# Stacking q and k for a three-product attention score: six transfers per tile become four

## The chip, the core and the metric

The kernel runs on one core of a Trainium2 chip. The metric is the device time of one execution in microseconds (us). Engines that matter here: PE (TensorE, matrix products), DVE (VectorE), ACT (ScalarE), POOL (GpSimd) and SP (SyncE), which here does nothing but issue transfers. Transfers are carried out by 16 DMA engines that all read from one queue which SP fills in order. Two on-chip memories appear: SBUF (128 partitions, the working memory) and PSUM (where PE writes).

## What is computed

One transformer layer on x of shape 4 x 256 x 512: a layer norm with a learned shift and scale, attention with 32 heads of 16 dimensions, a gated residual, a second layer norm, and a feed-forward part with a router over 16 low-rank experts, again gated. The part that the change touches is the score of the attention:

```
qkv = hidden_states @ w_attn + b_attn
q, k, v = jnp.split(qkv, 3, axis=-1)
scores = jnp.einsum('bqhd,bkhd->bhqk', q, k) * SCALE
bias = slopes[:, None, None] * rel[None, :, :]
scores = jnp.where(causal[None, None], scores + bias[None], -jnp.inf)
attn = jax.nn.softmax(scores, axis=-1)
out = jnp.einsum('bhqk,bkhd->bqhd', attn, v).reshape(B, S, HIDDEN)
```

All of it is float32 in the reference. The kernel gets its accuracy by splitting a value into a high part (rounded to the format that PE multiplies fast) and a low part (the rest), and adding three products: high with high, low with high, high with low.

## The kernel before

**Stages.** Work runs batch by batch (b = 0 to 3). For each b the projections of q and k are made in four tiles of eight heads (tile t, in the order 0, 2, 3, 1). A tile's product (`qk_tile`, PE) lies in PSUM with q in columns 0 to 255 and k in columns 256 to 511. ACT adds the bias and writes the high parts (`qk_high`, L636); DVE subtracts these from the sum and writes the low parts (`qk_low`, L920). Both write a small staging buffer `qk`, with one slot for every second tile.

**The stack.** PE wants the three products of one head in a single pass. So each head has three blocks of 16 rows: in `qs` q high, q low, q high; in `ks` k high, k high, k low. Above them lie rows for the position bias, written once at the start by POOL (L473) and ACT (L603), and two rows for the negative maximum, which come later. In the staging buffer a tile has its 128 (dimension, head) pairs on 128 partitions; in the stack the 16 dimensions lie on 16 partitions and the eight heads side by side. The move is made by transfers that SP issues in `stack` (L336): six per tile, each of 128 pieces of 1 KB (256 numbers), to 16 partitions. There are 16 such stacks, 96 transfers.

**Who waits for a stack.** The scores of a tile (`scores`, `both_scores`, L1360 and L1367 on PE) wait until all transfers of the tile have landed (semaphore `stack_in`). `qk_high` of the tile after the next also waits for it, since it overwrites the slot. When the scores of a half of the heads have their maximum (DVE L938, L942), the negative maximum is transposed (PE L1440), copied out (ACT L664) and written into the stack by four small transfers (`shift`, L348, `qs<-mT`); the transposed scores that go into the softmax (L1373, L1379) wait for these.

**What sets the order.** Every engine's program is written out by hand; SP's list of `stack`, `shift`, loads of weights and of x (`load_mod`, `load_x`, `ffn_weight`) and gate rows (`spread_gate`, L319) stands in L385 to L444. SP issues strictly in this order and waits where a step's data isn't there. The transfers of one queue begin in the order of issue.

Other users of the buffers that change: `idle_r` (products on zeros at the start), `hparts` (the staging buffer is used again for the second layer norm's output once the last stacks have landed), and `oparts` (the stacks are used again for the experts' part).

Of the kernel before, what the change touches and what calls it, by code (L numbers as in the profile page):

```python
# [12 lines left out]
F32 = mybir.dt.float32  # L13
F32R = mybir.dt.float32r
# [6 lines left out]
P = 128  # L21
B, S, D = 4, 256, 512
H, DH = 32, 16
E, R = 16, 64
QT = S // P
KC = D // P
EC = E * R // P
HT = P // DH
# [17 lines left out]
ROWS = 64  # L46
# [7 lines left out]
def group(g):  # L54

    return TILE_ORDER[g // 2], GH * (g % 2)
# [32 lines left out]
def build(nc, x, w_qk, w_v, b_qk, b_v, w_proj, b_proj, w_base, b_base, w_ar, w_b, c_t, w_mod,  # L89
          sel, ident, ident16, causal, row_terms, iota, gate_rows, out):  # L90
    with ExitStack() as ctx:
        def sb(name, shape, dt=F32):
            return ctx.enter_context(nc.sbuf_tensor(name, shape, dt))

        def sem(name):
            return ctx.enter_context(nc.semaphore(name))
# [5 lines left out]
        nb = EC * D  # L102
# [3 lines left out]
        wp2 = sb("wp2", [P, 2, KC, D], F32R)  # L106
        war2 = sb("war2", [P, 2, KC, AR], F32R)

        qs = sb("qs", [P, H // 2, S], F32R)
        ks = sb("ks", [P, H // 2, S], F32R)  # L110

        xs = sb("xs", [P, B * QT, D])
        arena = sb("arena", [P, 10 * 1024])
# [21 lines left out]
        proj_stage = arena[:, 5120:7168].rearrange("p (c n) -> p c n", c=KC)  # L135
        hT = [sb(f"hT{p}", [P, KC * S], F32R) for p in range(2)]
        hf = [sb(f"hf{i}", [P, 2 * S]) for i in range(2)]
        qk = [sb(f"qk{p}", [P, 2, 2 * S], F32R) for p in range(2)]
        aT = [sb(f"aT{p}", [P, KC * S], F32R) for p in range(2)]
        gate = [sb(f"gate{i}", [P, D]) for i in range(2)]  # L140
        gbias = sb("gbias", [P, D])
# [9 lines left out]
        sc = sb("sc", [P, KC, P // KC])  # L151
        mod_part = hf
        idle_s = gates[:, 0:D // 2].bitcast(BF16)
        idle_r = qk[0][:, 0, 0:S]
        gtmp = [hf[i][0:64, :] for i in range(2)]
        sel_s = sb("sel_s", [P, B])
        idn = sb("idn", [P, P])
# [47 lines left out]
        stack_in = [sem(f"stack_in{t}") for t in range(NT)]  # L205
# [18 lines left out]
        def filled(eng, *key):  # L224

            eng.wait_ge(work_full, WORK[key] + 1)
            return work[:, WORK[key] % 2, :]

        def bank_free(*key):
            return work_free[WORK[key] % 2]  # L230

        def read_out(eng, *key):

            eng.wait_ge(work_free[WORK[key] % 2], WORK[key] // 2 + 1)
# [9 lines left out]


        def hparts(n):
            bufs = hT if n < B or n % 2 == 0 else [qk[0][:, :, :].rearrange("p a n -> p (a n)"),
                                                   qk[1][:, :, :].rearrange("p a n -> p (a n)")]
            return [t[:, :].rearrange("p (c q) -> p c q", c=KC) for t in bufs]

        def gate_k(k):

# [6 lines left out]
        aparts = [t[:, :].rearrange("p (c q) -> p c q", c=KC) for t in aT]  # L259

        def oparts(b):
            st = qs if b % 2 == 0 else ks
            return [st[:, p * EC:(p + 1) * EC, :] for p in range(2)]


        chunks = []
        for o, t in enumerate(TILE_ORDER):
            parts = [wq[p][:, :, 2 * P * t:2 * P * (t + 1)] for p in range(2)]
# [5 lines left out]
        for i in range(EC + KC):  # L274
            dst = wbase if i < KC else wb
# [8 lines left out]
        def _(sp):  # L284
# [36 lines left out]
            def stack(b, t):  # L321

                slot = TILE_ORDER.index(t) % 2
                hp, i0 = t // 2, HT * (t % 2)
                read_out(sp, "QK", b, t)
                if b == 0:
                    if i0 == 0:
                        sp.wait_ge(rows_low, 2)
                    else:
                        sp.wait_ge(rows_high, 1)  # L330
                else:
                    sp.wait_ge(st_done, NG * (b - 1) + 2 * (TILE_ORDER.index(t) + 1))
                for dst, at, parts in ((qs, 0, (0, 1, 0)), (ks, S, (0, 0, 1))):
                    for r, p in enumerate(parts):
                        row = ROWS * hp + DH * r
                        sp.dma_start(dst[row:row + DH, i0:i0 + HT, :].bitcast(F32),  # L336
                                     qk[p][:, slot, at:at + S].bitcast(F32)).then_inc(stack_in[t], 16)

            def shift(b, u):

# [256 lines left out]
        def _(act):  # L597
# [3 lines left out]
            for j, dst in enumerate((qs, ks)):  # L601
                for i in range(HT, 2 * HT):
                    ins = act.activation(dst[:, i, :], by_pos[:, j, :], ACT.Identity, bias=by_head[:, j, i:i + 1])  # L603
# [25 lines left out]
            def qk_high(b, t):  # L629
                o = TILE_ORDER.index(t)  # L630
                prev = TILE_ORDER[(o + 2) % 4]
                if o >= 2 or b:
                    act.wait_ge(stack_in[prev], 96 * (b + (o >= 2)))
                w = filled(act, "QK", b, t)
                for j in range(2):
                    ins = act.activation(qk[0][:, o % 2, j * S:(j + 1) * S], w[:, j * S:(j + 1) * S],  # L636
                                         ACT.Identity, bias=bias_qk[:, NT * j + t:NT * j + t + 1])
                ins.then_inc(qk_hi, 1)

# [218 lines left out]
        def _(dve):  # L858
            step = [0]

            def link(ins):

                step[0] += 1
                ins.then_inc(dve_step, 1)
                dve.wait_ge(dve_step, step[0])
# [33 lines left out]
            def split_h(n, i):  # L899

                read_out(dve, "T", n, i)
                hi, lo = [p[:, 2 * i:2 * i + 2, :].rearrange("p c q -> p (c q)") for p in hparts(n)]
                if 0 < n <= B:
                    dve.wait_ge(work_full, WORK["V", n - 1, QT - 1] + 1)
                elif n == B + 1:
                    dve.wait_ge(stack_in[3], 96 * B)
                    dve.wait_ge(stack_in[1], 96 * B)
                elif n > B + 1:
                    dve.wait_ge(base_done, n - B - 1)
                    dve.wait_ge(work_full, WORK["RX", n - B - 2] + 1)  # L910
                link(dve.tensor_copy(hi, hf[i][:, :]))
                dve.tensor_tensor(lo, hf[i][:, :], hi.bitcast(F32), ALU.subtract).then_inc(h_split, 1)

            def qk_low(b, t):
                o = TILE_ORDER.index(t)
                w = filled(dve, "QK", b, t)
                dve.wait_ge(qk_hi, NT * b + o + 1)
                for j in range(2):
                    at = slice(j * S, (j + 1) * S)
                    ins = dve.scalar_tensor_tensor(out=qk[1][:, o % 2, at], in0=w[:, at],  # L920
                                                   scalar=bias_qk[:, NT * j + t:NT * j + t + 1],
                                                   in1=qk[0][:, o % 2, at].bitcast(F32),
                                                   op0=ALU.add, op1=ALU.subtract)
                ins.then_inc(bank_free("QK", b, t), 1)

# [352 lines left out]
        def _(pe):  # L1278
# [57 lines left out]
            def score_masks(b, g):  # L1336

                n = NG * b + g
                s_ = s_bank(n)
                if n > GH:  # L1340
                    pe.wait_ge(max_done, n)
                elif n >= 2:
                    pe.wait_ge(max_done, n - 1)
                late = s_[:, 0:GH * S].rearrange("p (h k) -> p h k", h=GH)
                for a in range(2):
                    pe.matmul(late[:, 2 * a:2 * a + 2, P:S], idn16[:, :],
                              mask[:, :].unsqueeze(1).broadcast_to([P, 2, P]), start=True, stop=False,
                              skip_group_check=True)
# [7 lines left out]
            def late_scores(b, g, l):  # L1356

                rows, i0 = head_rows(g, ROW_SHIFT)
                s_ = s_bank(NG * b + g)
                return pe.matmul(s_[:, l * S:(l + 1) * S], qs[rows, i0 + l, P:S], ks[rows, i0 + l, :],  # L1360
                                 start=False, stop=True, skip_group_check=True)
# [8 lines left out]
            def first_keys(g, l):  # L1370

                rows, i0 = head_rows(g, ROWS)
                return pe.matmul(score[:, 1, l * S:(l + 1) * S], ks[rows, i0 + l, 0:P], qs[rows, i0 + l, :],  # L1373
                                 start=True, stop=True)
# [7 lines left out]
            def scores(b, g):  # L1382

                score_masks(b, g)
                pe.wait_ge(stack_in[group(g)[0]], 96 * (b + 1))
                for l in range(GH):
                    late_scores(b, g, l)
                    m = early_scores(b, g, l)
                m.then_inc(s_done, 1)
# [10 lines left out]
            def both_scores(b, g):  # L1400

                nb, ng = (b, g + GH) if g < GH else (b + 1, g - GH)
                score_masks(nb, ng)
                pe.wait_ge(stack_in[group(ng)[0]], 96 * (nb + 1))
                if b or g:
                    pe.wait_ge(exp_done, NG * b + g)
                else:
                    pe.wait_ge(max_done, GH)
                pe.wait_ge(shift_in[group(g)[0] % 2], 64 * (b + 1))
                for l in range(GH):  # L1410
                    late_scores(nb, ng, l)
                    first_keys(g, l)
                    ms = early_scores(nb, ng, l)
                    mt = second_keys(g, l)
                ms.then_inc(s_done, 1)
                mt.then_inc(st_done, 1)
# [465 lines left out]
```

## Time and profile before

| | before |
|---|---|
| median of 3 runs | 341.11 us (339.72 to 343.63) |
| the profiled execution, its own time | 343.41 us |
| its span, first to last instruction | 341.7 us |
| mean granted clock of PE | 0.967 |
| busy: PE, DVE, ACT, POOL | 310.4, 231.5, 126.8, 116.2 us |
| transfers of the stacks | 96 of 128 KB, 12.6 MB of the 34.45 MB that all transfers move |

A row of a profile names a line of the kernel (L336), the engine, and what is written from what (`qs<-qk`). SPq is SP issuing a transfer; "DMA qs<-mT" is the time from an issue to the landing. "Busy" of PE counts pipelined products and is no measure of how near to its peak it is; the clock is given as a share of full speed.

### The profile page before, as it was taken

How to read it: one execution, taken by the hardware profiler on the slowest of the kernel's cores; microseconds unless marked ns; L12 is line 12 of the kernel's file. 1: busy time of each engine (PE TensorE's matmuls, PEld its weight loads, DVE VectorE, ACT ScalarE, POOL GpSimd, SP SyncE). 2: the span in 40 equal slices, each digit the busy share in tenths (PEclk: the TensorE clock that was granted, in tenths of full speed). 3: DMA queues.
4: the chain of work that ended last, by engine and by line, in shares of the span. 5: the costliest groups of instructions: out<-in, count | busy, mean ns of one | idle time of the engine just before them, and what ended most of it. 6: DMA issues, size and time to landing. Idle time of an engine off the chain costs nothing.

```text
span 341.7 us, 6399 instructions
## 1 busy us (share of the span) xinstructions
PE 310.4 (91%) x2383; PEld 236.6 (69%) x2384; DVE 231.5 (68%) x631; ACT 126.8 (37%) x207; POOL 116.2 (34%) x131
## 2 busy tenths in 40 slices
PE   8898796797899999999999996998998999999995
PEld 3487641476687786886786874866766788788883
DVE  1567399656486775676982778788759887857532
ACT  7363105153253263362553531474653302220200
POOL 6312000112231257430304417453538053914700
PEclk9899998879999999999999999699999999999998
DMA  6999999609947177076153695312300000030201
GB/s 227 398 348 116 117 240 166 233 3 190 154 91 95 38 92 98 3 111 80 33 62 62 82 147 60 123 33 66 128 29 32 33 0 32 33 92 1 94 31 61
DMA packets 24750, 34.45 MB, mean 101 GB/s; under 512 B 3464, under 2 KB 16392, under 8 KB 24464
## 3 DMA queue, kind: packets, MB, share of 16 engines
q1 hardware_dynamic: 24720, 34.05, 48.3%
q8 instruction: 19, 0.31, 0.4%
q14 instruction: 11, 0.09, 0.1%
HBM read 19.08 MB, written 2.11 MB: 62 GB/s over the span
## 4 chain that ended last, share of the span: by engine, by line
PE 68%; DVE 12%; DMA 8%; SPq 5%; issue 4%; ACT 2%; DVEq 0%; ACTq 0%
PE work L1292 8%; PE work L1294 6%; PE work L1293 6%; PE score L1292 6%; PE score L1294 6%; PE score L1293 6%; PE work L1431 6%; PE score L1360 6%; SPq L336 3%; DMA qs<-mT 3%; DVE smax L938 3%; DMA xs<-in_x 3%; DMA ks<-qk 3%; PE work L1451 2%; DVE score L942 2%
## 5 line engine op out<-in xcount | busy, mean ns | idle before, releaser
L519 POOL TENSOR_SCALAR_AFFINE_SELECT arena<-arena 128x512 f32<-128x512 f32 x64 | 39.9, 648 | 121.5 <-ACT arena L673 121.5
L673 ACT ACTIVATE arena<-score 128x1536 f32<-128x1536 f32 x32 | 46.5, 1454 | 42.8 <-PE score L1379 41.1
L938 DVE TENSOR_REDUCE smax<-score 128x4 f32<-128x1024 f32 x32 | 39.0, 1219 | 15.2 <-PE score L1367 15.2
L1360 PE MATMUL score<-ks,qs 52*128 52x256 f32 x128 | 35.9, 355 | 5.6 <-DMA qs<-mT 3.5
L1292 PE MATMUL work<-hT,W 128*128 128x256 f32 x128 | 39.1, 305 | 0.8 <-DVE W L897 0.8
L1293 PE MATMUL work<-hT,W 128*128 128x256 f32 x128 | 36.7, 287 | 0.0
L1294 PE MATMUL work<-hT,W 128*128 128x256 f32 x128 | 36.6, 286 | 0.0
L1373 PE MATMUL score<-qs,ks 64*128 64x256 f32 x128 | 35.9, 355 | 0.0
L1360 PEld LDWEIGHTS score<-ks,qs 52*128 52x128 f32 x128 | 24.7, 193 | 13.0 <-issue 10.3
L942 DVE CUSTOM_DVE_ANT_0 score<-score,mask 128x128 f32<-128x128 f32 x128 | 33.0, 319 | 0.0
L1379 PE MATMUL score<-qs,ks 64*128 64x128 f32 x128 | 28.8, 225 | 0.0
L1367 PE MATMUL score<-ks,qs 52*128 52x128 f32 x128 | 28.8, 225 | 0.0
L920 DVE SCALAR_TENSOR_TENSOR qk<-work,bias_qk,qk 128x256 fp32r<-128x256 f32 x32 | 14.0, 479 | 21.0 <-ACT qk L636 17.5
L1292 PEld LDWEIGHTS work<-hT,W 128*128 128x128 f32 x128 | 24.8, 194 | 3.0 <-DVE W L897 1.2
L648 ACT COPY arena<-work 128x256 f32<-128x256 f32 x32 | 11.9, 372 | 36.5 <-PE work L1431 36.5
L1373 PEld LDWEIGHTS score<-qs,ks 64*128 64x128 f32 x128 | 24.7, 193 | 0.9 <-issue 0.9
L1367 PEld LDWEIGHTS score<-ks,qs 52*128 52x128 f32 x128 | 25.1, 196 | 0.0
L1379 PEld LDWEIGHTS score<-qs,ks 64*128 64x128 f32 x128 | 25.1, 196 | 0.0
L1293 PEld LDWEIGHTS work<-hT,W 128*128 128x128 f32 x128 | 25.0, 195 | 0.0
L1294 PEld LDWEIGHTS work<-hT,W 128*128 128x128 f32 x128 | 25.0, 195 | 0.0
L636 ACT ACTIVATE qk<-work,bias_qk 128x256 fp32r<-128x256 f32 x32 | 13.4, 470 | 29.4 <-PE work L1294 17.8
L532 POOL TENSOR_TENSOR arena<-arena 128x1024 f32<-128x1024 f32 x8 | 16.0, 2016 | 21.6 <-DVE arena L1023 17.7
(165 smaller groups left out, 765.9 us busy)
## 6 DMA issues: line engine op xcount, KB each, us to landing
qs<-qk SPq DMA_DIRECT2D x48, 128.0 KB, 4.3
ks<-qk SPq DMA_DIRECT2D x48, 128.0 KB, 5.4
arena<-in_w_mod SPq DMA_DIRECT2D x4, 1024.0 KB, 7.2
xs<-in_x SPq DMA_DIRECT2D x4, 512.0 KB, 8.5
arena<-in_w_qk SPq DMA_DIRECT2D x4, 512.0 KB, 9.5
xs<-in_w_mod SPq DMA_DIRECT2D x2, 1024.0 KB, 9.8
gate<-gate_rows SPq DMA_DIRECT2D x8, 256.0 KB, 3.8
arena<-in_w_b SPq DMA_DIRECT2D x8, 256.0 KB, 2.8
```

What stands on the lines that cost most here:

```text
L519: ins = pool.affine_select(out=part, in_=part, compare_op=ALU.is_ge, fill=0.0, base=0, pattern=[[0, GH], [1, P]], channel_multiplier=-1)
L673: act.activation(probs[:, g % 2, :], score[:, 1, :], ACT.Exp, scale=SCORE_SCALE).then_inc(exp_done, 1)
L938: dve.tensor_reduce(smax[:, u, 1, col:col + GH], sc_[:, 0:GH * S].rearrange("p (h k) -> p h k", h=GH), AX_X, ALU.max)
L942: ins = dve.tensor_tensor_reduce(out=sc_[:, at:at + P], in0=sc_[:, at:at + P], in1=mask[:, :], scale=1.0, scalar=-3.0e38, op0=ALU.add, op1 ...
L1292: pe.matmul(dst, lhs[0], rhs[0], start=start, stop=False, **kw)
L1293: pe.matmul(dst, lhs[1], rhs[0], start=False, stop=False, **kw)
L1294: return pe.matmul(dst, lhs[0], rhs[1], start=False, stop=stop, **kw)
L1360: return pe.matmul(s_[:, l * S:(l + 1) * S], qs[rows, i0 + l, P:S], ks[rows, i0 + l, :], start=False, stop=True, skip_group_check=True)
L1367: return pe.matmul(s_[:, GH * S + l * P:GH * S + (l + 1) * P], qs[rows, i0 + l, 0:P], ks[rows, i0 + l, 0:P], start=True, stop=True)
L1373: return pe.matmul(score[:, 1, l * S:(l + 1) * S], ks[rows, i0 + l, 0:P], qs[rows, i0 + l, :], start=True, stop=True)
L1379: return pe.matmul(score[:, 1, GH * S + l * P:GH * S + (l + 1) * P], ks[rows, i0 + l, P:S], qs[rows, i0 + l, P:S], start=True, stop=True)
L1431: m = pe.matmul(w[VW * l:VW * (l + 1), kt * P:S], v[b % 2][:, kt, HT * t + j0 + l, :], rhs, start=(kt == 0), stop=(kt == QT - 1), skip_gro ...
```

## The change

`qs` and `ks` become one tensor `kq` in which k and q of a head lie side by side, so that the rows of one head are 2 KB long. The staging buffer becomes one tensor too, with four parts per slot in the order k low, q high, k high, q low. In that order "k high, q low" and "k low, q high" are each 2 KB in one run, and they are just the second and third row block of a head. A stack is now four transfers: k high and q high to row block 0 (pieces of 1 KB), then both blocks 1 and 2 with pieces of 2 KB, k and q in one. The bytes moved stay the same, 768 KB per stack. The semaphore counts follow (96 becomes 64). `hparts` and `oparts` take their space from the new tensors.

```
-        qs = sb("qs", [P, H // 2, S], F32R)
-        ks = sb("ks", [P, H // 2, S], F32R)
+        kq = sb("kq", [P, H // 2, 2, S], F32R)
+        ks, qs = kq[:, :, 0, :], kq[:, :, 1, :]
...
-        qk = [sb(f"qk{p}", [P, 2, 2 * S], F32R) for p in range(2)]
+        qk = sb("qk", [P, 2, 4 * S], F32R)
+        K_LOW, HIGH, K_HIGH, Q_LOW = 0, S, 2 * S, 3 * S
...
-                for dst, at, parts in ((qs, 0, (0, 1, 0)), (ks, S, (0, 0, 1))):
-                    for r, p in enumerate(parts):
-                        row = ROWS * hp + DH * r
-                        sp.dma_start(dst[row:row + DH, i0:i0 + HT, :].bitcast(F32),
-                                     qk[p][:, slot, at:at + S].bitcast(F32)).then_inc(stack_in[t], 16)
+                row = ROWS * hp
+                heads = slice(i0, i0 + HT)
+                for dst, at in ((ks, K_HIGH), (qs, HIGH)):
+                    sp.dma_start(dst[row:row + DH, heads, :].bitcast(F32),
+                                 qk[:, slot, at:at + S].bitcast(F32)).then_inc(stack_in[t], 16)
+                for r, at in ((1, K_HIGH), (2, K_LOW)):
+                    sp.dma_start(kq[row + DH * r:row + DH * (r + 1), heads, :, :].bitcast(F32),
+                                 qk[:, slot, at:at + 2 * S].bitcast(F32)).then_inc(stack_in[t], 16)
...
-                    ins = act.activation(qk[0][:, o % 2, j * S:(j + 1) * S], w[:, j * S:(j + 1) * S],
+                    ins = act.activation(qk[:, o % 2, HIGH + j * S:HIGH + (j + 1) * S], w[:, j * S:(j + 1) * S],
...
-                pe.wait_ge(stack_in[group(g)[0]], 96 * (b + 1))
+                pe.wait_ge(stack_in[group(g)[0]], 64 * (b + 1))
```

Only SP's list has other instructions than before; PE, ACT, DVE and POOL run the same instructions in the same order, with other addresses. The first place is SP's list in the opening, from the stacks of batch 0 (tiles 0, 2 and 3) over two loads of weights to the stack of tile 1. Before:

```order
L336 DMA qs<-qk 16x8x256 x3
L336 DMA ks<-qk 16x8x256 x3
L336 DMA qs<-qk 16x8x256 x3
L336 DMA ks<-qk 16x8x256 x3
L336 DMA qs<-qk 16x8x256 x3
L336 DMA ks<-qk 16x8x256 x3
L354 DMA arena<-in_w_proj 128x2048
L363 DMA xs<-in_w_mod 128x4x512
L336 DMA qs<-qk 16x8x256 x3
L336 DMA ks<-qk 16x8x256 x3
```

The same place after the change, on SP:

```order
L336 DMA kq<-qk 16x8x256 x2
L339 DMA kq<-qk 16x8x512 x2
L336 DMA kq<-qk 16x8x256 x2
L339 DMA kq<-qk 16x8x512 x2
L336 DMA kq<-qk 16x8x256 x2
L339 DMA kq<-qk 16x8x512 x2
L357 DMA arena<-in_w_proj 128x2048
L366 DMA xs<-in_w_mod 128x4x512
L336 DMA kq<-qk 16x8x256 x2
L339 DMA kq<-qk 16x8x512 x2
```

No step moves past another; three stacks ahead of the weight loads are 12 transfers in place of 18. The second place is SP's list around the last two stacks of batch 3 (tiles 3 and 1), with the gate rows between them and the shift (`qs<-mT`) behind. Before:

```order
L319 DMA gate<-gate_rows 128x512
L336 DMA qs<-qk 16x8x256 x3
L336 DMA ks<-qk 16x8x256 x3
L348 DMA qs<-mT 1x8x256 x4
L383 DMA arena<-in_w_base 128x512 x4
```

The same place after the change:

```order
L319 DMA gate<-gate_rows 128x512
L336 DMA kq<-qk 16x8x256 x2
L339 DMA kq<-qk 16x8x512 x2
L351 DMA kq<-mT 1x8x256 x4
L386 DMA arena<-in_w_base 128x512 x4
```

The shift stands behind four transfers where it stood behind six. The order of the row blocks within a stack is also another: before 0, 1, 2 (q) and 0, 1, 2 (k), now 0, 0, 1, 2, where the last two are twice as long.

## Rows read from the trace of the kernel before

**Rows 1.** The page's busy times and its 40 slices of 8.5 us
```profile
PE 310.4 (91%) x2383; PEld 236.6 (69%) x2384; DVE 231.5 (68%) x631; ACT 126.8 (37%) x207; POOL 116.2 (34%) x131
...
GB/s 227 398 348 116 117 240 166 233 3 190 154 91 95 38 92 98 3 111 80 33 62 62 82 147 60 123 33 66 128 29 32 33 0 32 33 92 1 94 31 61
```

**Rows 2.** The page's chain that ended last, shares of the span by engine
```profile
PE 68%; DVE 12%; DMA 8%; SPq 5%; issue 4%; ACT 2%; DVEq 0%; ACTq 0%
```

**Rows 3.** The chain in order of time: start us, us, what
```profile
25.77 0.65 SPq L336
...
32.97 8.75 DMA ks<-qk
41.74 0.85 ACT qk L636 x2
...
85.31 4.96 DMA qs<-mT
...
205.98 5.15 DMA qs<-mT
```

**Rows 4.** Who waited for whom: engine line, total us, times, longest us
```profile
ACT qk L636 <- DMA ks<-qk: 11.6, 2, 6.1
...
PE score L1360 <- DMA qs<-mT: 3.5, 2, 2.3
...
PE score L1360 <- DMA ks<-qk: 2.1, 2, 1.2
```

**Rows 5.** SP's issues in order of time: start us, us, line, what, count
```profile
25.77 1.95 SPq L336 DMA_DIRECT2D qs<-qk  x3
...
199.94 1.84 SPq L336 DMA_DIRECT2D qs<-qk  x3
...
203.84 2.76 SPq L348 DMA_DIRECT2D qs<-mT  x4
```

**Rows 6.** Line L336 asked at four single issues: issue, then its landing
```profile
L336 SPq DMA_DIRECT2D qs<-qk x1: 652/652/652, 25.8 to 25.8; - x1
DMA to landing us min/median/max: 3.5/3.5/3.5
...
L336 SPq DMA_DIRECT2D qs<-qk x1: 615/615/615, 168.2 to 168.2; - x1
DMA to landing us min/median/max: 3.3/3.3/3.3
...
L336 SPq DMA_DIRECT2D ks<-qk x1: 598/598/598, 171.4 to 171.4; - x1
DMA to landing us min/median/max: 5.4/5.4/5.4
...
L336 SPq DMA_DIRECT2D ks<-qk x1: 603/603/603, 186.7 to 186.7; - x1
DMA to landing us min/median/max: 5.5/5.5/5.5
```

**Rows 7.** DMA rate in 40 slices of 0.4 us, from 26 to 42 us
```profile
GB/s 26 26 79 230 151 205 164 118 136 123 102 100 105 97 136 123 100 156 105 115 146 102 133 123 102 154 108 102 95 105 100 151 108 151 133 92 102 102 102 118
```

**Rows 8.** DMA rate in 40 slices of 0.25 us, from 168.18 to 178.18 us
```profile
GB/s 0 0 0 0 0 164 250 144 188 250 148 156 123 102 139 143 115 111 94 98 98 106 90 107 160 119 115 82 45 0 0 66 0 0 0 0 0 0 0 0
```

**Rows 9.** PE's products in order of time, with the idle time before
```profile
84.01 0.86 PE L1431 MATMUL work<-arena 128*32 128x256 f32 x16 [1.61 <-DVE qk L920]
...
90.41 0.35 PE L1360 MATMUL score<-ks,qs 52*128 52x256 f32 x1 [1.17 <-DMA qs<-mT]
...
211.26 0.35 PE L1360 MATMUL score<-ks,qs 52*128 52x256 f32 x1 [2.34 <-DMA qs<-mT]
```

**Rows 10.** A stretch: length, busy PE, PEld, DVE, ACT, POOL, clock, DMA share, GB/s
```profile
213.30:220.10 6.80, 6.22 (x36) 5.66 (x37) 6.09 (x23) 3.12 (x3) 2.05 (x3) 0.50 0.46 154
```

**Rows 11.** The chain from 115 to 200 us: first scores of tile 2, batch 3
```profile
193.88 0.31 PE score L1360
```

**Rows 12.** POOL's last row of the opening, line L473: duration ns, start us
```profile
L473 POOL TENSOR_TENSOR ks<-arena x1: 3602/3602/3602, 7.3 to 7.3; 128x2048 fp32r<-128x2048 f32 x1
```

More of the change, by code:

```diff
@@ L153, in build @@
         idle_s = gates[:, 0:D // 2].bitcast(BF16)
-        idle_r = qk[0][:, 0, 0:S]
+        idle_r = qk[:, 0, 0:S]
         gtmp = [hf[i][0:64, :] for i in range(2)]
@@ L246, in hparts @@
         def hparts(n):
-            bufs = hT if n < B or n % 2 == 0 else [qk[0][:, :, :].rearrange("p a n -> p (a n)"),
-                                                   qk[1][:, :, :].rearrange("p a n -> p (a n)")]
-            return [t[:, :].rearrange("p (c q) -> p c q", c=KC) for t in bufs]
+            bufs = [t[:, :] for t in hT] if n < B or n % 2 == 0 else [qk[:, 0, :], qk[:, 1, :]]
+            return [t.rearrange("p (c q) -> p c q", c=KC) for t in bufs]
         def gate_k(k):
@@ L261, in oparts @@
         def oparts(b):
-            st = qs if b % 2 == 0 else ks
-            return [st[:, p * EC:(p + 1) * EC, :] for p in range(2)]
+            half_ = kq[:, b % 2 * EC:(b % 2 + 1) * EC, :, :].rearrange("p h j q -> p (h j) q")
+            return [half_[:, p * EC:(p + 1) * EC, :] for p in range(2)]
         chunks = []
@@ L632, in qk_high @@
                 if o >= 2 or b:
[L633 removed]
+                    act.wait_ge(stack_in[prev], 64 * (b + (o >= 2)))
                 w = filled(act, "QK", b, t)
                 for j in range(2):
[L636 removed]
+                    ins = act.activation(qk[:, o % 2, HIGH + j * S:HIGH + (j + 1) * S], w[:, j * S:(j + 1) * S],
                                          ACT.Identity, bias=bias_qk[:, NT * j + t:NT * j + t + 1])
@@ L905, in split_h @@
                 elif n == B + 1:
-                    dve.wait_ge(stack_in[3], 96 * B)
-                    dve.wait_ge(stack_in[1], 96 * B)
+                    dve.wait_ge(stack_in[3], 64 * B)
+                    dve.wait_ge(stack_in[1], 64 * B)
                 elif n > B + 1:
@@ L919, in qk_low @@
                     at = slice(j * S, (j + 1) * S)
-                    ins = dve.scalar_tensor_tensor(out=qk[1][:, o % 2, at], in0=w[:, at],
+                    low, hi = (K_LOW if j else Q_LOW), HIGH + j * S
+                    ins = dve.scalar_tensor_tensor(out=qk[:, o % 2, low:low + S], in0=w[:, at],
                                                    scalar=bias_qk[:, NT * j + t:NT * j + t + 1],
-                                                   in1=qk[0][:, o % 2, at].bitcast(F32),
+                                                   in1=qk[:, o % 2, hi:hi + S].bitcast(F32),
                                                    op0=ALU.add, op1=ALU.subtract)
@@ L1403, in both_scores @@
                 score_masks(nb, ng)
-                pe.wait_ge(stack_in[group(ng)[0]], 96 * (nb + 1))
+                pe.wait_ge(stack_in[group(ng)[0]], 64 * (nb + 1))
                 if b or g:
```

## The prediction, made blind

> **What bounds the kernel now.** I read the page first: PE is busy for 310 of 341.7 us [rows 1], and the chain that ended last runs on PE for 68% of the span, on transfers for 8% and on SP's issues for 5% [rows 2]. So PE sets the time, and what a stack costs is only what PE, or the engines that feed it, wait for one. Next the chain in order of time, to find these places. There are three. In the opening SP issues the two stacks of tiles 0 and 2 one behind the other from 25.77 us on; the twelfth transfer is issued at 32.97, lands 8.75 us later, and ACT's next high part starts at 41.74 [rows 3]. At 85.31 and at 205.98 us the last transfer of a shift is issued and lands after 4.96 and 5.15 us [rows 3]; PE stood idle for 1.17 and 2.34 us before the products that need it [rows 9]. The list of waits confirms that these are all: ACT waited twice for a stack, PE twice for a stack (both in the opening) and twice for a shift [rows 4]. The other stacks land in time; the tightest of these is tile 2 of batch 3, whose last transfer, issued at 186.7, lands after 5.5 us, at 192.2, and is first used at 193.88 [rows 6, 11].
>
> **What a stack spends its time on.** Two readings are possible: SP's issues (the chain names them), or the moving of the bytes. An issue takes 0.65 us with its gap (three in 1.95 us) [rows 5]. In the opening the first transfer lands 3.5 us after its issue at 25.77, at 29.3 [rows 5, 6], the twelfth at 41.72 [rows 3]. Eleven landings in 12.4 us are one in 1.13 us, while issues come every 0.65 us. So the queue grows, from 3.5 to 8.75 us, and the pace is that of the transfers: 131 KB in 1.13 us, 116 GB/s. A stack that has the queue for itself looks the same: first issue at 168.2, landed 3.3 us later at 171.5; last issue at 171.4, landed 5.4 us later at 176.8 [rows 6], five landings in 5.3 us.
>
> Is it pieces or bytes that set this pace? At the start of the lone stack, with the same pieces of 1 KB, slices of 250 GB/s stand, twice [rows 8]. So a piece of 1 KB doesn't cap the pace at 100; something fills up after about 300 KB, and then the rate is 90 to 110 GB/s with bumps to 140 and 160 [rows 8]; in the opening, after its first 2 us, 95 to 110 with bumps of 130 to 156 about every 1.2 us, that is one per transfer [rows 7]. All bytes of a transfer go to 16 partitions, where loads that write 128 partitions reach 398 GB/s in the second slice of the page [rows 1]. I take it that the writing to so few partitions is the limit, by bytes. The change leaves both the bytes and the 16 partitions as they are.
>
> **The change part by part.** *Two issues fewer per stack*: 2 x 0.65 = 1.3 us of SP's time, 16 times. It is covered by the queue: in the opening the last issue ends 8 us before its landing [rows 3]. Behind the stack at 199.94 stands the shift, issued from 203.84 on [rows 5]; it would go out at 202.5, but its transfers stand in the same queue behind the stack's bytes, and the two land together. If the cover were gone, the issues would be worth 1.3 us per stack on the path (a rival, below).
>
> *Pieces of 2 KB for 512 of the 768 KB*: call d the change in time from a stack's first issue to its last landing. Bounds from the rows: if each transfer kept its 1.13 us whatever its pieces, four in place of six would take 2.3 us less (d = -2.3). From the other side: the bumps come where one transfer ends and the next begins, which for a while writes to two row blocks. Blocks 0,1,2,0,1,2 become 0,0,1,2, so two such changes of rows per stack are lost. Were all bumps lost, the 786 KB would go at the 98 GB/s of the flat slices [rows 8], in 8.0 us rather than 6 x 1.13 = 6.8: d = +1.2. A bump in [rows 8] is two slices of 0.25 us with some 40 GB/s over 100, so 20 KB, worth 0.2 us. Two lost would be +0.4; fewer semaphore updates and longer pieces may give a part back, and I take d = +0.2, near the row of flat slices since bytes are the limit by my reading.
>
> *Everything else at nothing.* Products, high and low parts have the same shapes, only other addresses. POOL and ACT now write the bias rows into `kq` in runs of 1 KB; POOL's last ends at 7.3 + 3.6 = 10.9 us [rows 12], 15 us ahead of the first stack. The smallest margin among the other stacks is 1.7 us (192.2 to 193.88), which d = +1.2 wouldn't use up.
>
> **The sum.** The opening has two stacks on the path (2d). The shift at 85.31 lands behind one stack (d), the one at 205.98 behind two that follow each other in the queue (2d). Together 5d = +1.0 us, on 343.4 us for the profiled execution, 344.4. That execution lies 2.3 us over the median of the runs, 341.1; carried over to it, the forecast is 342.1, no change that can be measured. The clock doesn't move by this: PE's 1.61 us of idle at 82 to 84 us left it full, the 2.34 us ahead of 211.26 [rows 9] were followed by 6.8 us at half, 1.2 of 2.4 GHz [rows 10], and the change doesn't take these below the first or the 1.17 us at 90.41 above the second.
>
> **Rivals.** *Pieces set the pace (faster).* d = -2.3: 4.6 us in the opening, the 1.17 and 2.34 us of idle at 90.41 and 211.26 gone, and with the latter the half clock of [rows 10], where 6.8 us would need 3.4. Together -11.5, to 329.6. For it speaks that a landing comes every 1.13 us for every transfer alike; against it the slices of 250 GB/s with pieces of the same size. The Trainium skill (Perfetto Trace Analysis, DMA Optimizations) states the rule behind this rival, that transfers below 2 KB carry much overhead and are better merged into larger ones; it also says (DMA: Bandwidth & Descriptors, Why small descriptors are slow) that moves from SBUF to SBUF don't pay for small pieces. The rows as read above side with the second. Chance 0.08.
>
> *Issues set the pace (faster).* The chain's SP part is then real: 4 of 12 issues in the opening and 2 of 6 at 199.94 go, 6 x 0.65 = -3.9. The idle at 211.26 would shrink to 1.0, less than the 1.61 that left the clock full, and the 3.4 of half clock go too: -7.3, to 333.8. Against it stands the growing queue. Chance 0.06.
>
> *The order of the row blocks costs more (slower).* Transfers that write the same rows for longer keep the rate at the floor of the slices: d between +0.5 and +1.2, 5d = +2.5 to +6, so 343.6 to 347.1. For it speaks that every slice over 130 in [rows 7] stands near a change from one transfer to the next; against it that the last two transfers, with 512 of the 768 KB, still write other rows than their predecessors. It decides from d = 0.7 on, where 5d passes 1%. Chance 0.14.
>
> **From these to the numbers.** My own case, d from -0.4 (two semaphore rounds and some gaps saved) to +0.5, has 0.72 and gives 339.1 to 343.6 us. A measurement of this kernel can tell about 1%, 3.4 us, from no change. The faster rivals lie past that (0.14 together); of the slower one two thirds, 0.10; the rest, 0.76, is within. The range goes from 338 to 345.5: it leaves out the two faster rivals and the upper third of the slower one, 0.18 in all, and takes in some spread of the runs below my own case.
>
> **What would show it.** In the changed kernel: the last of a lone stack's four landings comes about as long after the first issue as before (8.6 us, from 168.2 to 176.8); SP's issues of a stack take 2.6 us and the landing of the last one is further from its issue than 5.4 us; the flat slices stay at 95 to 110 GB/s, packets of 2 KB or not; ACT's wait in the opening and PE's two waits for a shift are as long as now, within 1 us. I am wrong if the flat slices move by a fifth or more, if the landing of the lone stack moves by over 1 us, or if a place that waits for nothing now begins to wait for a stack.

## The result, and the profile after

The change makes the kernel slower. The median after is 349.44 us (346.05 to 355.52, 10 runs) against 343.31 us before (338.50 to 347.02, 10 runs, the three shown above among them); the ratio is 1.0235 [1.0174, 1.0296], some 8 us, where the two medians differ by 6.1 us. Ratios here are of undisturbed runs alone, so they can differ from the quotient of two medians, and where too few such runs are left none is given. The first profiled execution after took 355.55 us, 6 us over the median; the rows below are of a second one of the same kernel (experiment `e11_changed_again`), at 350.01 us with a span of 348.3.

The page of the kernel after: busy times, clock by slices, the chain's shares, and the stacks' transfers (KB each, mean us to landing):

```profile
PE 317.9 (91%) x2384; PEld 241.4 (69%) x2384; DVE 231.6 (66%) x631; ACT 126.9 (36%) x207; POOL 116.0 (33%) x131
...
PEclk9989896999769999999999998599999999999999
...
PE 73%; DMA 10%; DVE 8%; issue 3%; SPq 3%; ACT 1%; POOL 0%; DVEq 0%; ACTq 0%; POOLq 0%
...
kq<-qk SPq DMA_DIRECT2D x32, 256.0 KB, 7.0
...
kq<-qk SPq DMA_DIRECT2D x32, 128.0 KB, 4.0
```

DVE, ACT and POOL are busy for the same time as in [rows 1], to 0.1 or 0.2 us. PE is busy for 7.5 us longer with the same products (2384 recorded here, 2383 before), so the products themselves ran longer. SP's issues fell from 5% to 3% of the chain [rows 2], transfers rose from 8% to 10%.

Where it lies is found by cutting both traces at the same products, the transposes of the maximum (L1440 before, L1444 after). Windows of the kernel before: start and end, length, busy PE, PEld, DVE, ACT, POOL, clock, DMA share, GB/s:

```profile
25.77:82.01 56.24, 46.01 (x306) 31.20 (x304) 38.95 (x107) 16.62 (x23) 6.73 (x10) 0.91 0.82 154
82.01:108.30 26.29, 23.43 (x251) 18.05 (x251) 18.43 (x62) 9.24 (x17) 5.53 (x10) 1.00 0.75 115
108.30:202.90 94.60, 91.18 (x885) 72.55 (x886) 63.65 (x209) 42.42 (x64) 32.99 (x44) 1.00 0.54 72
202.90:230.80 27.90, 23.58 (x206) 17.89 (x205) 22.72 (x61) 13.62 (x20) 15.37 (x18) 0.88 0.40 81
230.80:341.70 110.90, 102.94 (x604) 82.54 (x604) 76.52 (x168) 29.64 (x55) 45.86 (x36) 0.99 0.14 49
```

The same cuts of the kernel after:

```profile
25.42:80.10 54.68, 45.92 (x306) 30.97 (x304) 39.15 (x107) 16.56 (x23) 6.75 (x10) 0.91 0.85 157
80.10:111.80 31.70, 27.93 (x250) 21.93 (x250) 18.45 (x62) 9.22 (x16) 5.51 (x10) 0.84 0.66 96
111.80:206.30 94.50, 91.02 (x884) 72.51 (x885) 63.63 (x209) 42.47 (x64) 33.08 (x44) 1.00 0.53 72
206.30:237.30 31.00, 25.99 (x206) 19.18 (x205) 22.55 (x61) 13.63 (x20) 14.96 (x18) 0.78 0.37 74
237.30:348.30 111.00, 103.06 (x604) 82.59 (x604) 76.56 (x168) 29.70 (x55) 45.93 (x36) 1.00 0.15 48
```

Two stretches hold it: 26.3 us became 31.7, and 27.9 became 31.0, together 8.5 us. In both the clock is lower (0.84 against 1.00, 0.78 against 0.88). They are the stretches of the two shifts that the prediction named. The eight stacks that are issued in the middle cost nothing (94.6 and 94.5). The opening was 1.6 us shorter, which is chance: it ends at 80.1 us here, at 85.0 in the first profiled execution of the same kernel, and at 83.7 and 84.5 in experiments whose program is the same up to there (`e12`, `e4`). The two stretches of that first execution took 32.3 and 31.0 us, much as here.

The two waits, in PE's products of the kernel after in order of time, with the idle time before:

```profile
89.44 0.35 PE L1364 MATMUL score<-kq 52*128 52x256 f32 x1 [2.10 <-DMA kq<-mT]
...
215.34 0.55 PE L1364 MATMUL score<-kq 52*128 52x256 f32 x1 [3.02 <-DMA kq<-mT]
```

In [rows 9] they were 1.17 and 2.34 us. The runs at half clock (1.2 of 2.4 GHz) at these two places, as windows of the kernel after; the second begins 1.0 us ahead of the product, still in the wait:

```profile
91.40:101.60 10.20, 10.20 (x64) 8.77 (x65) 6.60 (x26) 2.93 (x5) 1.43 (x3) 0.50 0.23 42
214.30:227.90 13.60, 11.87 (x87) 9.16 (x87) 8.65 (x26) 3.54 (x4) 4.88 (x7) 0.50 0.23 77
```

Before, the first of these two runs at half clock wasn't there at all, and the second lasted for 6.8 us [rows 10]. So from the first wait's end to the next cut took 17.9 us before (90.41 to 108.3) and 22.4 after (89.44 to 111.8): the wait itself grew by 0.9 us, the work behind it by 4.5. At the second place the wait grew by 0.7 and the work behind it from 19.5 to 22.0.

### The profile page after: what moved, and what is told of

Its sections match the earlier page's. It is cut to its first block, busy times and chain, and to the rows that moved or that the text cites. A ratio compares the mean times of both kernels' runs of the same rounds, so it can differ in the third digit from the quotient of the medians.

```text
span 353.8 us, 6367 instructions
## 1 busy us (share of the span) xinstructions
PE 321.7 (91%) x2383; PEld 244.3 (69%) x2384; DVE 231.5 (65%) x631; ACT 126.9 (36%) x207; POOL 115.9 (33%) x131
## 4 chain that ended last, share of the span: by engine, by line
PE 64%; DMA 13%; DVE 10%; issue 6%; SPq 3%; POOL 2%; ACT 1%; DVEq 0%; POOLq 0%; ACTq 0%
PE work L1296 7%; PE work L1435 7%; PE score L1364 6%; PE work L1298 6%; PE work L1297 6%; PE score L1296 5%; PE score L1298 5%; PE score L1297 5%; DMA xs<-in_w_mod 5%; DMA kq<-mT 4%; DMA xs<-in_x 3%; PE work L1455 2%; PE score L1350 2%; PE work L1307 2%; DVE smax L942 2%
## 5 line engine op out<-in xcount | busy, mean ns | idle before, releaser
L1364 PE MATMUL score<-kq 52*128 52x256 f32 x128 | 37.4, 366 | 6.7 <-DMA kq<-mT 5.7
L1377 PE MATMUL score<-kq 64*128 64x256 f32 x128 | 37.5, 367 | 0.0
L1364 PEld LDWEIGHTS score<-kq 52*128 52x128 f32 x128 | 25.7, 201 | 14.3 <-issue 13.0
L1383 PE MATMUL score<-kq 64*128 64x128 f32 x128 | 29.5, 230 | 0.0
L1371 PE MATMUL score<-kq 52*128 52x128 f32 x128 | 29.4, 230 | 0.0
L1296 PEld LDWEIGHTS work<-hT,W 128*128 128x128 f32 x128 | 25.3, 198 | 2.8 <-DVE W L900 1.2
L1377 PEld LDWEIGHTS score<-kq 64*128 64x128 f32 x128 | 25.7, 201 | 0.9 <-issue 0.9
L1383 PEld LDWEIGHTS score<-kq 64*128 64x128 f32 x128 | 26.3, 205 | 0.0
L1371 PEld LDWEIGHTS score<-kq 52*128 52x128 f32 x128 | 26.3, 205 | 0.0
L1296 PE MATMUL score<-W,kq 128*128 128x512 f32 x64 | 25.8, 403 | 0.0
L1297 PEld LDWEIGHTS work<-hT,W 128*128 128x128 f32 x128 | 25.4, 199 | 0.0
L1298 PEld LDWEIGHTS work<-hT,W 128*128 128x128 f32 x128 | 25.3, 198 | 0.0
L1298 PE MATMUL score<-W,kq 128*128 128x512 f32 x64 | 25.0, 391 | 0.0
```

Of the source, the lines that this page charges most:

```text
L1296: pe.matmul(dst, lhs[0], rhs[0], start=start, stop=False, **kw)
L1297: pe.matmul(dst, lhs[1], rhs[0], start=False, stop=False, **kw)
L1298: return pe.matmul(dst, lhs[0], rhs[1], start=False, stop=stop, **kw)
L1371: return pe.matmul(s_[:, GH * S + l * P:GH * S + (l + 1) * P], qs[rows, i0 + l, 0:P], ks[rows, i0 + l, 0:P], start=True, stop=True)
L1383: return pe.matmul(score[:, 1, GH * S + l * P:GH * S + (l + 1) * P], ks[rows, i0 + l, P:S], qs[rows, i0 + l, P:S], start=True, stop=True)
```

## The experiments

Two theories stood at first. **Order and clock**: the new order of the row blocks makes the shifts land later, and the longer wait lets PE's clock fall. **Something else in the new layout**: the tensors side by side, or the long pieces. The table has what each kernel's trace shows of the two places: us from the last issue of the first shift (at 85.31 before) to its landing, PE's idle time before the product that needs it, the length of the stretch between the cuts (as above, cut to 0.1 us), and idle time and stretch of the second place. The last two columns are a stack that has the queue for itself, from its first issue to its last landing (tile 0 of batch 3), and the mean of eight stacks, from tile 1 of batch 1 to tile 3 of batch 3. A dash stands where the chain doesn't pass that landing, or PE didn't wait. "Filled" is explained at `e4`.

| kernel | landing | idle 1 | stretch 1 | idle 2 | stretch 2 | lone stack | mean of 8 |
|---|---|---|---|---|---|---|---|
| before | 4.96 | 1.17 | 26.3 | 2.34 | 27.9 | 8.7 | 8.75 |
| `e1` six, old order | 4.75 | 0.94 | 27.6 | 2.35 | 29.3 | 8.7 | 8.83 |
| `e2` six, grouped | 5.94 | 2.12 | 31.7 | 3.58 | 30.6 | 9.2 | 9.46 |
| `e8` six, blocks 0 and 2 first | 6.83 | 3.01 | 32.7 | 4.17 | 31.0 | 9.5 | 9.72 |
| `e3` four, alternating | 5.57 | 1.76 | 32.9 | 2.92 | 30.9 | 8.8 | 8.87 |
| after (`e11`) | 5.90 | 2.10 | 31.7 | 3.02 | 31.0 | 8.8 | 8.94 |
| `e12` after, first filled | - | - | 26.9 | 2.93 | 29.9 | 8.8 | 8.95 |
| `e4` after, both filled | 5.95 | 0.39 | 27.3 | 0.69 | 25.8 | 8.8 | 8.94 |
| `e10` after, four filled | 6.00 | 0.45 | 28.7 | 0.69 | 25.8 | 8.9 | 8.87 |
| `e9` before, four filled | - | - | 26.1 | 0.37 | 25.9 | 9.0 | 8.87 |

The means are good to some 0.1 us only: `e9`, with the old transfers, and `e10`, with the new ones, have the same.

**`e1_six_old_order`: the new tensors, the old six transfers in the old order.** The other edits against the kernel after are the counts, 64 to 96, in this and the next kernels with six transfers.

```diff
...
+                for dst, r, at in ((qs, 0, HIGH), (qs, 1, Q_LOW), (qs, 2, HIGH),
+                                   (ks, 0, K_HIGH), (ks, 1, K_HIGH), (ks, 2, K_LOW)):
+                    r0 = row + DH * r
+                    sp.dma_start(dst[r0:r0 + DH, heads, :].bitcast(F32),
                                  qk[:, slot, at:at + S].bitcast(F32)).then_inc(stack_in[t], 16)
```

> The new tensors (k and q side by side, one staging buffer), but six transfers of 1 KB pieces per stack in the old order of row blocks (q 0,1,2, then k 0,1,2). If the transfers made the loss (their order, or their pieces of 2 KB), this is back at the time of before, ratio 0.995 to 1.005, and PE's idle ahead of the first scores that need the shift of batch 0 (1.17 us before, 2.64 us in the changed kernel) is near 1.2 us. If the layout made it (other addresses for PE, ACT and DVE), it stays near the changed kernel, ratio about 1.02.

Measured: 1.0031 [0.9972, 1.0089]. The layout costs nothing that this interval can tell, so at most 1%; the median of all ten runs, 346.92 us, lies 2.9 us over that of before on the same chip (343.99). Waits are those of before, landings nearly so. In its profile a run at half clock stands from 91.1 to 94.5 us all the same, which the trace of before doesn't have, and the one at the second place is longer than the 6.8 us of [rows 10]:

```profile
91.10:94.50 3.40, 3.40 (x29) 2.44 (x31) 2.20 (x6) 0.00 (x0) 0.00 (x0) 0.50 0.00 0
210.50:220.70 10.20, 9.53 (x70) 7.20 (x70) 6.97 (x25) 3.55 (x4) 3.71 (x5) 0.50 0.31 103
```

So with nearly equal waits the two stretches of `e1` take 2.7 us more than those of before, with 13.6 us at half clock against 6.8. Single traces of the old order differ by that much; against `e1` the kernel after loses 5.8 us in the two stretches in place of 8.5.

**`e2_six_new_order`: six transfers of 1 KB pieces, in the grouped order 0, 0, 1, 1, 2, 2.** Against `e1`:

```diff
-                for dst, r, at in ((qs, 0, HIGH), (qs, 1, Q_LOW), (qs, 2, HIGH),
-                                   (ks, 0, K_HIGH), (ks, 1, K_HIGH), (ks, 2, K_LOW)):
+                for dst, r, at in ((ks, 0, K_HIGH), (qs, 0, HIGH), (ks, 1, K_HIGH),
+                                   (qs, 1, Q_LOW), (ks, 2, K_LOW), (qs, 2, HIGH)):
```

> As the one before, but the six transfers of 1 KB pieces go in the changed kernel's order of row blocks: k 0, q 0, k 1, q 1, k 2, q 2. Theory ORDER (longer runs on the same rows lose overlap): ratio near 1.02 as in the changed kernel, and the stack of tile 0, batch 1 takes about 11.0 us from first issue to last landing. Theory PIECES (transfers of 2 KB pieces let the 16 DMA engines drift apart, so that the last of them is late): ratio 0.995 to 1.005, and that stack takes about 10.3 us as before.

Measured: 352.54 us, no ratio; each of its four runs (347.95 to 355.14) lies over the highest of 19 runs of before on the same chip (347.83). Between `e1` and `e2` only the order differs, and the shift lands 1.2 us later. The chain in order of time of `e1`:

```profile
82.17 4.75 DMA kq<-mT
```

and of `e2`:

```profile
84.25 5.94 DMA kq<-mT
```

So the order makes a loss at least as large as that of the change; pieces of 2 KB aren't needed for it. Four transfers with longer pieces give some back in the stack itself: with `e2` the lone stack takes 9.2 us, after 8.8. The mark set on tile 0 of batch 1 (11.0 or 10.3 us) decided nothing: that stack took 9.66 us in `e1`, 10.45 in `e2` and 10.56 after. Line L338 of `e2` at the stack's first issue and its last two, with their landings:

```profile
L338 SPq DMA_DIRECT2D kq<-qk x1: 615/615/615, 172.9 to 172.9; - x1
...
L338 SPq DMA_DIRECT2D kq<-qk x2: 603/606/608, 175.6 to 176.2; - x2
...
DMA to landing us min/median/max: 5.7/5.8/6.0
```

and lines L336 and L339 of the kernel after at the first issue and the last two:

```profile
L336 SPq DMA_DIRECT2D kq<-qk x1: 615/615/615, 171.7 to 171.7; - x1
...
L339 SPq DMA_DIRECT2D kq<-qk x2: 601/604/607, 173.0 to 173.6; - x2
...
DMA to landing us min/median/max: 5.6/6.2/6.8
```

The last landings are at 182.2 (`e2`) and 180.4 (after). But the first shift lands as late after as in `e2` (5.90, 5.94).

**`e8_blocks_0_2_first`: six transfers of 1 KB pieces, in the order 0, 2, 0, 2, 1, 1.** If all that counts is to change the row block, this is as good as the old order. If blocks 0 and 2, which lie 32 partitions apart, share a way into the memory, it is as bad as staying on one block for four transfers.

```diff
...
+                for dst, r, at in ((ks, 0, K_HIGH), (ks, 2, K_LOW), (qs, 0, HIGH),
+                                   (qs, 2, HIGH), (ks, 1, K_HIGH), (qs, 1, Q_LOW)):
```

> Six transfers of 1 KB pieces in the order k 0, k 2, q 0, q 2, k 1, q 1: blocks 0 and 2 (partitions 0 to 15 and 32 to 47) alternate, only the last pair writes the same rows. Theory SAME ROWS (two transfers in a row to the same 16 partitions lose the overlap): a lone stack takes 8.7 to 8.9 us as in the old order, ratio near 1.00 to 1.01. Theory SHARED PORT (partitions 32 apart share a way into the memory, as the Trainium skill, SBUF - State Buffer, Door 1, has it): blocks 0 and 2 count as the same, a lone stack takes 9.4 us or more as in the new order with 1 KB pieces, ratio 1.02 or more.

Measured: 355.88 us (354.48 to 359.92, four runs), all above the highest of before on that chip (352.56): the slowest of all. Line L338 of `e8` at the first and the last two issues of the lone stack:

```profile
L338 SPq DMA_DIRECT2D kq<-qk x1: 615/615/615, 176.2 to 176.2; - x1
...
L338 SPq DMA_DIRECT2D kq<-qk x2: 598/600/602, 178.8 to 179.5; - x2
...
DMA to landing us min/median/max: 5.9/6.1/6.2
```

It changes the row block four times, and is slower than `e2`, which does so twice. So it isn't any change of rows that helps, but one to rows 16 partitions away. Of these a stack has four in the old order (0-1, 1-2, 0-1, 1-2), two in `e2`, one in `e8`. The lone stack takes 8.7, 9.2 and 9.5 us, and the means over eight stacks are 8.83, 9.46 and 9.72 us: each that is lost costs some 0.3 us.

**`e3_2k_alternating`: four transfers as after, in the order 0, 1, 0, 2.** `one` is a transfer of 1 KB pieces to row block 0, `both` one of 2 KB pieces, k and q, to block 1 or 2.

```diff
...
+                one(ks, K_HIGH)
+                both(1, K_HIGH)
+                one(qs, HIGH)
+                both(2, K_LOW)
```

> Four transfers as in the changed kernel, but in the order k 0, both 1, q 0, both 2, so that no two neighbours write the same row block. Theory ORDER: d falls back to about 0, the idle ahead of the shift's scores to 1.2 to 1.5 us, no new stretch at half clock, ratio 1.00 to 1.01. Theory PIECES: as the changed kernel, 1.015 to 1.03.

Measured: 1.0105 [1.0011, 1.0198], 348.84 us. Landing and waits lie between the old order and the kernel after; against the latter it is not told apart, and both half-clock stretches are there (13.7 us each). So what was expected of the order, a landing as of before and no new half clock, didn't come. By the count of changes to rows 16 partitions away it needn't: the order 0, 1, 0, 2 has two of them, as 0, 0, 1, 2 has. With four transfers, of which one goes to block 1, no order has more.

**`e4_changed_filled`: the kernel after, with the two waits filled.** Ahead of each wait for a shift PE writes the masks of the next half's scores (two products, L1350). Here it writes the same masks 8 and 10 times more. Nothing of the result changes, and no transfer.

```diff
+FILL = {8: 8, 28: 10}
...
-                for a in range(2):
+                for a in (0, 1) * (1 + FILL.get(n, 0)):
                     pe.matmul(late[:, 2 * a:2 * a + 2, P:S], idn16[:, :],
```

> The changed kernel with PE kept busy in the two waits for a shift: the mask products ahead of these scores are repeated, 8 pairs at the first place and 10 at the second (about 1.8 and 2.2 us at full clock; they write the same values again). Theory CLOCK (most of the loss is the stretch at half clock that follows a wait of over 2 us): both stretches, 10 us and 14 us at half in the profile, go or get shorter, and 4 to 8 us come back, ratio to before 0.995 to 1.005, although the stacks land no earlier. If the loss were the waits alone, nothing comes back and the ratio stays near 1.02.

Measured: 342.85 us, 0.999 [0.9947, 1.0034]: the loss of 2.35% is gone. The shifts land as late as without it, as the chain of `e4` shows:

```profile
87.84 5.95 DMA kq<-mT
...
209.19 5.81 DMA kq<-mT
```

and the cuts of `e4` show the clock at full in both stretches:

```profile
84.50:111.80 27.30, 25.20 (x266) 19.62 (x267) 18.44 (x62) 9.22 (x17) 5.54 (x10) 1.00 0.77 112
206.30:232.10 25.80, 22.89 (x225) 17.12 (x224) 22.36 (x61) 13.64 (x20) 15.38 (x18) 1.00 0.44 89
```

Against the kernel after (31.7 and 31.0) that is 4.4 and 5.2 us, with landings that moved by no more than 0.14 us: the clock's part. Against before, the first stretch keeps 1.0 us, about the 0.9 by which the shift lands later.

**`e12_changed_one_filled`: only the first wait filled (`FILL = {8: 8}`).**

> The changed kernel with only the first of the two waits for a shift filled (8 pairs). It tells how the part of the clock divides: if the first stretch is the larger part of what was lost anew (the kernel before has none there, and 6.8 us at the second), 3 to 5 of the 6.5 us that both fillings gave come back: ratio 1.003 to 1.012, and the stretch at half clock after the second wait stays.

Measured: 344.37 us, 1.0027 [0.9855, 1.0199], too wide to size it; but the trace tells the two places apart. (The profiled execution is the longest of the four, 347.68 us, with 13.7 us at half clock in its opening, ahead of both places.) The cuts of `e12`:

```profile
83.70:110.60 26.90, 25.15 (x266) 19.55 (x266) 18.43 (x62) 9.21 (x16) 5.53 (x10) 1.00 0.75 112
205.20:235.10 29.90, 25.01 (x206) 18.37 (x205) 22.48 (x61) 13.62 (x20) 14.93 (x18) 0.83 0.39 77
```

The first, filled, runs at full clock; the second, with its 2.93 us of idle, at 0.83.

**`e5_before_two_filled` and `e6_before_four_filled`: the same on the kernel before.** `e5` has `FILL = {8: 4, 28: 8}`. `e6` adds 16 products each ahead of two waits of the opening, into the PSUM bank that PE writes next.

```diff
+            def fill(n, *key):
+                k = WORK[key]
+                pe.wait_ge(work_free[k % 2], k // 2)
+                for _ in range(n):
+                    pe.matmul(work[:, k % 2, 0:2 * P], idn16[:, :],
+                              mask[:, :].unsqueeze(1).broadcast_to([P, 2, P]), start=True, stop=True,
...
+            fill(16, 'MT', 0, 0)
             max_transpose(0, 0)
...
+            fill(16, 'PV', 0, 0)
             both_scores(0, 1)
```

> The kernel before, its six transfers untouched, with PE kept busy in the same two waits for a shift (4 and 8 extra pairs of mask products). Theory CLOCK: the half-clock stretch after the second wait (6.8 us in its profile, worth up to 3.4) goes; ratio 0.985 to 0.995. Then the changed kernel with its filling (0.999) stays 2 to 4 us behind this one, which is what the later landings cost by themselves. If the filling gained nothing here, ratio 1.00.

> As the one before, and PE is kept busy in two more waits of the first 70 us, ahead of the first transposed maximum (2.25 us idle before) and ahead of the second pair of scores (2.45 us idle), with 16 products each into the PSUM bank that is written next. Theory CLOCK: the half-clock stretches at 56 and at 66 us (3.4 and 6.8 us) go too, worth up to 5 us: ratio 0.970 to 0.985. If these stretches are not on the path that sets the end (DVE is busy there), 0.985 to 0.995 as with two.

Measured: 339.56 us (338.18 to 341.72) and 338.08 us (337.47 to 340.11), four runs each, where seven of before went from 338.54 to 352.56; no ratio. The trace of `e5` has 3.4 us at half clock behind the filled first wait, that of `e6` none. `e6` was measured again, with more rounds, beside its twin on the changed kernel.

**`e9_before_four_filled_long` (`e6` again) and `e10_changed_four_filled` (`e4` with the two fills of `e6`).**

> The kernel before with four filled waits once more, timed in more rounds for an interval. Theory CLOCK: 338 us, ratio 0.975 to 0.988, and less spread of the runs than the kernel before has.

> The changed kernel with the same four waits filled. What is left between this and the kernel before with four filled waits is what the later landings cost with the clock kept up: by the two waits for a shift and the opening 2 to 4 us, so 340 to 342 us, ratio 0.985 to 0.997. If the later landings cost nothing by themselves it equals 338; if the loss were more than clock and waits, 344 or more.

Measured: `e9` 338.65 us, 0.9841 [0.9768, 0.9914], faster than both kernels of this study; `e10` 342.41 us, 0.9993 [0.9953, 1.0033]. The two fills of the opening add little to `e4` (342.85) or to `e5` (339.56). With all waits filled the change still costs 3.8 us (342.41 less 338.65). The cuts of `e9`:

```profile
79.40:105.50 26.10, 24.30 (x258) 18.80 (x258) 18.44 (x62) 9.22 (x16) 5.54 (x10) 1.00 0.79 114
...
200.10:226.00 25.90, 22.64 (x222) 16.66 (x221) 22.64 (x61) 13.64 (x20) 15.63 (x18) 1.00 0.42 86
```

and of `e10`:

```profile
80.10:108.80 28.70, 26.52 (x266) 20.56 (x267) 18.46 (x62) 9.22 (x17) 5.50 (x10) 0.94 0.75 105
...
204.10:229.90 25.80, 22.91 (x225) 17.09 (x223) 22.32 (x61) 13.62 (x20) 15.35 (x18) 1.00 0.43 89
```

The second place costs nothing any more. At the first, 2.6 us remain, with a clock of 0.94; `e4`, with the same products ahead of the same wait, kept it full and had 1.2 us over `e9`. Between the two places `e10` lost another 0.7 us (95.3 against 94.6), where PE waited 0.8 us for another shift. Why `e10` lost some of its clock at the first place isn't settled; `e5` and `e7` did too. Of seven traces with this wait filled, three have 3.4 us at half clock behind it, so the filling doesn't hold the clock there every time; behind the second wait none of six has any. So not all of the 3.8 us is the later landing itself.

**`e7_2k_alternating_filled`: `e3` with the fills of `e10`.**

> Four transfers in the alternating order k 0, both 1, q 0, both 2, with all four waits filled. If the order of the row blocks and the clock are the whole loss, this equals the kernel before with four filled waits within 1%: ratio 0.97 to 0.99. If transfers of 2 KB pieces cost something of their own, it stays 1% or more behind that.

Measured: 341.50 us (341.10 to 342.09, four runs), no ratio. It isn't told apart from `e10`, and doesn't reach `e6` on the same chip, whose highest run is 340.11. It stays 1.0% behind that (338.08). By what was expected, pieces of 2 KB would then cost something of their own; but this order has two changes to rows 16 partitions away where `e6` has four, and no run separates the two.

**`e11_changed_again`: the kernel after, unchanged**, for a second profile beside `e12`.

> The changed kernel as it is, for a second profile: the execution profiled first took 355.5 us, 6 over its median. The same marks are expected: idle of 2 us or more ahead of the scores that wait for the shift of batch 0 and of batch 3, each followed by a stretch at half clock that is not there, or shorter, in the kernel before; lone stacks of 8.9 us. Ratio 1.015 to 1.03.

Measured: 350.54 us, 1.0211 [1.0043, 1.038], the same loss again. Its rows are those at the top.

## Why the prediction was wrong, step by step

**The places** held. The waits that end last are still ACT's in the opening and PE's for the two shifts. The list of waits of the kernel after has (engine, line, total us, times, longest us):

```profile
ACT qk L639 <- DMA kq<-qk: 11.7, 2, 6.1
...
PE score L1364 <- DMA kq<-mT: 5.1, 2, 3.0
```

where [rows 4] has 11.6 and 3.5. No stack that landed in time before is late now.

**The drain sets the pace, not SP's issues**: held. Two issues fewer per stack gained nothing. The last issue of the lone stack is now 6.8 us ahead of its landing, further than the 5.4 of [rows 6], which is the mark that the text set.

**Bytes, not pieces**: held in size. From its first issue at 171.66 the lone stack after shows these slices of 0.25 us:

```profile
GB/s 0 0 0 0 0 156 258 148 180 250 139 123 115 98 98 131 164 98 123 115 107 115 98 98 172 139 106 82 33 0 0 0 0 0 0 0 0 0 66 0
```

The floor is 98, the bumps 131 to 172, with pieces of 2 KB much as with 1 KB [rows 8]. The forecast d of +0.2 us for a stack was measured as +0.1 here and as +0.2 in the mean of eight. But the text's two parts of it were both too small: the grouped order alone costs 0.5 us in the lone stack (8.7 to 9.2, `e1` and `e2`) and 0.6 in the mean, where the text had 0.4, and longer pieces in fewer transfers give 0.4 and 0.5 back, where the text had 0.2. Two of the eight stacks of `e2` (9.7 and 10.8 us) raise its mean; the other six are at 9.2. So d came out by two errors that offset each other.

**The sum of the waits**, 5d = +1.0, was near: opening +0.1, first shift +0.9, second +0.7, together 1.7 us. Its terms were mis-sized. The two stacks of the opening cost next to nothing, where 2d = +0.4 stood. The shift at 85.31, priced at one d = +0.2, lands 0.9 us later (5.90 against 4.96), more than the stack ahead of it loses; the order can do that, since `e1` and `e2` differ in it alone, and by 1.2 us there. Between that stack and the shift SP issues a load of x. Counted from the stack's first issue, the stack has landed after 10.3 us before and 10.6 after, the load after 12.2 and 12.4, the shift after 13.2 and 14.1. So the load hands on what the stack loses, 0.2 or 0.3 us, and some 0.7 more arise between its landing and the shift's (1.0 us before, 1.7 after). From `e1` to `e2` the load lands 0.8 us later, and the last part grows from 1.5 to 1.9. Why that part grows stays open; it is longer in `e1` too, whose order is the old one.

**"The clock doesn't move by this"** is the step that failed. It compared single waits: 1.61 us that left the clock full, 2.34 us that didn't, and the 1.17 us that the change wouldn't take above the second. The wait became 2.10 us, still under the second, and 10.2 us at half clock followed; and the stretch that was already at half went from 6.8 to 13.6 us, which the text had held fixed. By these two traces the clock's part at the two places is 4.5 and 2.5 us, 7 of the 8.5 us, and `e4` takes the whole loss away without moving a transfer. A wait's length alone doesn't tell what follows: in `e1` 3.4 us at half clock came behind a wait of 0.94. What does decide it stays open. Every sign that the text set for being wrong stayed quiet, as the waits grew by less than 1 us and the lone stack by 0.1: it had set none on the clock.

**The rivals.** *The order of the row blocks costs more* had the cause and the sign. Its price, at most 6 us from waits alone, and its point, d = 0.7, left out the clock: d = 0.2 in the stack, with 0.9 at the shift, was enough for a loss of 2.35%. The range cut off more of it than the text says, too: 345.5 is reached at d = 0.9, so nearer half than a third of it lay outside. *Pieces set the pace* fell: the lone stack takes 8.8 us, where 2.3 off the 8.7 of before would be 6.4. The Trainium skill's rule behind it (Perfetto Trace Analysis, DMA Optimizations) is worth at most half a microsecond of nine here (`e2` against after), and what the Trainium skill says of moves from SBUF to SBUF (DMA: Bandwidth & Descriptors, Why small descriptors are slow) is what the runs agree with. *Issues set the pace* fell too: fewer issues, and no wait shorter.

**Why the order counts.** The stack is the slower the fewer changes to rows 16 partitions away it has (8.83, 9.46, 9.72 us). The Trainium skill (SBUF — State Buffer, Door 1: The DMA port swizzle) says that partitions 32 apart lie behind the same port of the memory, and that the rate depends on how many of the 16 ports the partitions reach; by its table blocks 0 and 2 share four ports, and block 1 has four others. `e8` agrees, with 0.9 us more in the mean than the old order. From that page's 436 GB/s for 16 ports, four would give 109, as an estimate; the flat slices above are 98 to 123. That two neighbours in the queue overlap where they write different ports is inferred from the three orders and the bumps; no trace here shows a port.

## What to carry to other kernels

Price a transfer that PE waits for by what the clock does behind the wait, not by the wait alone: here 1.6 us more of waiting came with 7 us of slower products. Where such a wait can't be removed, harmless products that fill it are cheap, though they didn't hold the clock every time: in four waits of the kernel before they gave 0.9841 [0.9768, 0.9914], and on the kernel after they took back its loss. When transfers that write few partitions are merged, look at which groups of partitions neighbours in the queue write: here those 16 apart went faster than the same group or one 32 away, and the merge leaves fewer such changes whatever its order.

## What was not expected

A stack's time depends on the order in which its row blocks are written, by 0.9 us of 9 between the old order and the slowest one tried of the same six transfers (means of 8.83 and 9.72 us). And a delay grows on its way: 0.6 us per stack by the order alone became 1.2 us at the landing of a shift behind it (4.75 to 5.94), and 4.1 us in the stretch (27.6 to 31.7). The clock itself varies between executions: the opening of the kernel after ended at 80.1 us in one and at 85.0 in another.
